# Graph network on one core: scales from a bound, halves written in the dense stages, turning by transpositions

## The diff under test

Three things are changed. The scales of all three passes are made once, in the preparation, from the greatest magnitude of x, the weights' absolute column sums, the biases and the cap on the degree. The halves of passes 2 and 3 and their rows of the table are then written unit by unit inside the dense stages, by ScalarE, VectorE and a queue of SyncE, which also takes the table's stores of pass 1. The turning is two transpositions a pair; the scale is taken out by ScalarE's copy, and VectorE adds the two halves in two operations. The hardware loops of the dense stages are unrolled. The diff, cut:

```diff
-def stagger(eng, stages, count):
+def stagger(stages, count):
     depth = max(k for k, _ in stages)
...
+    for s in range(count + depth):
         for k, body in stages:
-            if low <= k <= high:
-                body(s - k, (odd - k) % 2)
...
-    with eng.Fori(early // 2, count // 2) as i:
-        for odd in range(2):
-            step(2 * i + odd, odd, 0, depth)
...
+            if 0 <= s - k < count:
+                body(s - k, (s - k) % 2)
@@ prepare, TensorE @@
+                            if c == CHUNKS - 2:
+                                pe.wait_ge(abs_made, 1)
+                                for m in range(2):
+                                    nc.tensor.matmul(ps_tile[:, m:m + 1], abs_gcn[:, H * m:H * m + H], ones[:, 0:1],
+                                                     start=True, stop=True)
+                                nc.tensor.matmul(ps_tile[:, 2:3], abs_1, ones[0:F, 0:1], start=True,
+                                                 stop=True).then_inc(sums_made, 1)
+                        pe.wait_ge(worst, 1)
+                        nc.tensor.transpose(ps_tile[0:1, P:2 * P], top[:, :], ident[:, :]).then_inc(spread, 1)
                         pe.wait_ge(win_ready, 1)
...
                         last.then_inc(deg_made, 1)
+                        pe.wait_ge(x_most, 1)
+                        nc.tensor.matmul(ps_tile[:, 3:4], ones[0:1, :], bits[:, 0:1].bitcast(F32), start=True,
+                                         stop=True).then_inc(x_sent, 1)
+                        pe.wait_ge(first_most, 1)
+                        for m in range(2):
+                            nc.tensor.matmul(ps_tile[0:1, 2 * P:2 * P + F], most[:, m:m + 1], abs_fuse[:, m, :],
+                                             start=m == 0, stop=m == 1)
...
+                        pe.wait_ge(powers, 1)
+                        nc.tensor.matmul(ps_tile[:, 5:5 + 3 * PASSES], ones[0:1, :],
+                                         bits[:, 2 * PASSES:5 * PASSES].bitcast(F32), start=True,
+                                         stop=True).then_inc(powers_sent, 1)
@@ prepare, VectorE @@
+                        dve.wait_ge(x_loaded, 16)
+                        for u in range(UNITS):
+                            last = nc.vector.tensor_reduce(
+                                tops[:, u:u + 1], X[:, UB * u:UB * u + UB, :].rearrange("p a b -> p (a b)"), AX,
+                                ALU.max, apply_absolute_value=True)
+                        chain.link(last)
+                        nc.vector.tensor_reduce(top[:, :], tops[:, :], AX, ALU.max).then_inc(worst, 1)
                         dve.wait_ge(masks_read, CHUNKS)
...
                                                 ALU.subtract).then_inc(win_ready, 1)
-                        dve.wait_ge(x_loaded, 16)
-                        for u in range(UNITS):
-                            nc.vector.tensor_reduce(
-                                tops[:, u:u + 1], X[:, UB * u:UB * u + UB, :].rearrange("p a b -> p (a b)"), AX,
-                                ALU.max, apply_absolute_value=True)
+                        dve.wait_ge(spread, 1)
+                        nc.vector.tensor_reduce(bits[:, 0:1].bitcast(F32), ps_tile[0:1, P:2 * P], AX,
+                                                ALU.max).then_inc(x_most, 1)
                         dve.wait_ge(deg_made, 1)
...
+                        chain.link(nc.vector.tensor_scalar(most[:, 4:5], ps_tile[:, 3:4], math.sqrt(MAXDEG + 1), None,
+                                                           ALU.mult))
+                        chain.link(nc.vector.scalar_tensor_tensor(most[:, 0:2], ps_tile[:, 0:2], most[:, 4:5],
+                                                                  abs_b[:, 0:2], ALU.mult, ALU.add))
...
+                        dve.wait_ge(powers_sent, 1)
+                        nc.vector.tensor_copy(scales[:, :], ps_tile[:, 5:5 + 3 * PASSES])
@@ Parts: the old scale chain goes, new functions @@
+            def __init__(self, tag, nth, units):
+                self.table, self.nth, self.units = tables[nth], nth, units
...
+            def high(self, act, u):
+                own = self.own(u)
+                nc.scalar.activation(HL[:, own, 0:F], Hf[:, own, :], ACT.Copy,
+                                     scale=scale(self.nth)).then_inc(self.hi_made, 1)
+            def low(self, dve, u):
+                own = self.own(u)
+                dve.wait_ge(self.hi_made, u + 1)
+                nc.vector.scalar_tensor_tensor(HL[:, own, F:2 * F], Hf[:, own, :], scale(self.nth), HL[:, own, 0:F],
+                                               ALU.mult, ALU.subtract).then_inc(self.low_made, 1)
+            def store(self, eng, u):
+                own = self.own(u)
+                eng.wait_ge(self.low_made, u + 1)
+                eng.dma_start(self.table.rearrange("(p h) f -> p h f", p=P)[:, own, :],
+                              HL[:, own, :]).then_inc(self.table_written, 16)
...
+        def halves(turned):
+            whole = turned[:, 0:2 * P].rearrange("p (a f) -> p a f", f=2 * F)
+            return whole[:, :, 0:F], whole[:, :, F:2 * F]
@@ Finish.shift @@
-                    nc.vector.tensor_tensor(part, Hf[:, own, :], sums.rearrange("p (a f) -> p a f", f=F),
-                                            ALU.add).then_inc(added, 1)
+                    high, low = halves(sums)
+                    chain.link(nc.vector.tensor_tensor(part, Hf[:, own, :], high, ALU.add))
+                    nc.vector.tensor_tensor(part, part, low, ALU.add).then_inc(added, 1)
@@ turning @@
-        def merge_parts(to, sums_t):
+        def turn_parts(to, sums_t):
             for c in range(2):
-                mm = nc.tensor.matmul(to[:, F * c:F * c + F], sums_t[:, P * c:P * c + P], merge[:, :], start=True,
-                                      stop=True)
+                mm = nc.tensor.transpose(to[:, P * c:P * c + P], sums_t[:, P * c:P * c + P], ident[:, :])
             return mm
@@ first_sum, VectorE and ScalarE (later_sum alike) @@
-                            add_pair(pair, ps_node[:, 0:2 * F], True).then_inc(added, 1)
+                            high, low = halves(ps_node)
+                            nc.vector.tensor_tensor(pair_rows(pair), pair_rows(pair), high, ALU.add) \
+                                .then_inc(half_added, 1)
+                            dve.wait_ge(half_added, e + 1)
+                            nc.vector.tensor_tensor(pair_rows(pair), pair_rows(pair), low, ALU.add).then_inc(added, 1)
...
-                            nc.scalar.activation(sums_t[:, e % 3, :], ps_out[:, 0:DP], ACT.Copy).then_inc(copied, 1)
+                            nc.scalar.activation(sums_t[:, e % 3, :], ps_out[:, 0:DP], ACT.Copy,
+                                                 scale=undo(0)).then_inc(copied, 1)
@@ later_sum: entry @@
-                            if t == 2:
-                                parts.wait_table(sp)
...
-                        parts.tensor(pe)
...
-                                if t == 0 and h % parts.CUT == 0:
-                                    pe.wait_ge(parts.low_made, h // parts.CUT + 1)
...
-                        parts.scalar(act)
...
-                        parts.vector(dve)
@@ gcn_dense (mlp of the messages alike) @@
-                            dve.wait_ge(out_made, u + 1)
-                            nc.vector.tensor_reduce(
-                                tops[:, bass.ds(u, 1)],
-                                Hf[:, bass.ds(UB * u, UB), :].rearrange("p j f -> p (j f)"), AX, ALU.max,
-                                apply_absolute_value=True)
-                        stagger(dve, [(3, elu), (4, leave), (2, negative)], UNITS)
+                        def low(u, c):
+                            parts.low(dve, u)
+                        stagger([(3, elu), (5, low), (4, leave), (2, negative)], UNITS)
...
+                        def high(u, c):
+                            act.wait_ge(out_made, u + 1)
+                            parts.high(act, u)
+                        stagger([(1, copy), (3, exp), (2, linear), (4, high)], UNITS)
...
+                    @block.sync
+                    def _(sp):
+                        for u in range(UNITS):
+                            parts.store(sp, u)
```

More of the change, by code:

```diff
@@ L18 @@
 import functools
+import math
 from contextlib import ExitStack
@@ L71 @@
 BANK = 512
+PASSES = 3
 MAXCOUNT = 16
@@ L267, in build, with scale, undo, undo_rows @@
         trash = sb("trash", [P, 1], F32)
+        def scale(nth):
+            return scales[:, nth:nth + 1]
+        def undo(nth):
+            return scales[:, PASSES + nth:PASSES + nth + 1]
+        def undo_rows(nth):
+            return scales[:, 2 * PASSES + nth:2 * PASSES + nth + 1]
         def prepare():
@@ L322, in prepare @@
                     nc.sbuf_tensor("bad", [P, 6], F32) as bad, nc.sbuf_tensor("sums", [1, 6], F32) as sums, \
```

(109 more changed lines are left out.)

79 lines of the change are left out of this document (50 added, 29 removed).

## The computation

```python
def gcn(h, W, b):                      # norm = dinv[src] * dinv[dst]
    m = (h @ W)[src] * norm[:, None]
    return segment_sum(m, dst, num_segments=N) + b
h = concatenate([elu(gcn(X[:, :32], W_nuc, b_nuc)), elu(gcn(X[:, 32:], W_surf, b_surf))], axis=1)
x = layernorm(x + softmax(gcn(h, W_fuse, b_fuse), axis=1))
y = mlp3(x[src], WM1, bM1, WM2, bM2, WM3, bM3)        # 64 -> 128 -> 128 -> 64, relu
z = segment_sum(y, dst, num_segments=N)
x = layernorm(x + mlp3(concatenate([x, z], axis=-1), WU1, bU1, WU2, bU2, WU3, bU3))
```

## Where the time went without the edit

| | |
|---|---|
| time, median of 3 runs | 2089.12 us (2088.06 to 2090.53) |
| the profiled execution | 2092.67 us, of which its span 2090.9 us |
| busy: TensorE, VectorE, ScalarE, GpSimd | 90%, 57%, 43%, 55% of the span |
| preparation, to the end of the halves | 0 to 129 us |
| pass 1 | 131 to 826 us |
| convolution, dense | 826 to 930 us |
| pass 2, with the softmax | 933 to 1436 us |
| message network, dense | 1436 to 1517 us |
| pass 3 | 1519 to 1992 us |
| update network and output | 1992 to 2091 us |
| GpSimd, mean of one gather of 128 rows | 1.05 us, 1032 of them |

### One profiled run, no edit

One profiled execution on the slowest core, in us unless ns is written; L12 is line 12 of the kernel. 1 busy time (PEld: TensorE's weight loads), 2 busy tenths in 40 slices (PEclk: granted clock), 3 DMA queues, 4 the chain that ended last, 5 costly groups with the idle time before them and its releaser, 6 DMA issues. The chain is left out here.

```text
span 2090.9 us, 42386 instructions
## 1 busy us (share of the span) xinstructions
PE 1882.6 (90%) x17277; PEld 1657.6 (79%) x17277; DVE 1199.2 (57%) x2265; ACT 908.3 (43%) x1880; POOL 1154.9 (55%) x1115
## 2 busy tenths in 40 slices
PE   0139999999999999979999999995979999999996
PEld 0129999999999997767998898984769999999964
DVE  5779999999999994662435534445521111111158
ACT  6559999999999995640000000002210000000043
POOL 3256666666666660105777777760047777777510
PEclk9989999999999999989999999997989999999998
DMA  4335555555555553018877787850088787877402
GB/s 117 104 124 203 204 211 195 209 204 203 203 199 207 204 202 127 0 54 338 311 292 288 277 312 274 296 184 0 0 336 318 288 309 286 308 300 294 185 14 48
DMA packets 73836, 430.20 MB, mean 206 GB/s; under 512 B 33879, under 2 KB 38000, under 8 KB 58928
## 3 DMA queue, kind: packets, MB, share of 16 engines
q1 hardware_dynamic: 35600, 377.48, 46.0%
q0 software_dynamic: 35024, 40.44, 7.3%
q10 hardware_dynamic: 3024, 9.64, 1.1%
HBM read 289.40 MB, written 138.07 MB: 204 GB/s over the span
## 5 line engine op out<-in xcount | busy, mean ns | idle before, releaser
L903 POOL DMA_INDIRECT rows<-table_dram,row_idx x1032 | 1086.7, 1053 | 567.6 <-issue 296.2
L1309 PE MATMUL ps_sum<-region,HL 128*128 128x256 fp8e4 x7644 | 885.9, 275 | 10.1 <-DMA region<-counts_dram 5.1
L1309 PEld LDWEIGHTS ps_sum<-region,HL 128*128 128x128 f16 x7644 | 746.4, 99 | 96.6 <-DMA region<-counts_dram 5.3
L1175 PE MATMUL ps_out<-region,HL 128*128 128x256 fp8e4 x3822 | 623.1, 273 | 2.3 <-ACT sums_t L1112 1.8
L1158 ACT ACTIVATE region<-ps_cnt 128x392 uint16<-128x392 f32 x1248 | 608.2, 517 | 36.5 <-PE ps_cnt L1196 25.9
L1196 PE MATMUL ps_cnt<-hot_k,hot_l 128*128 128x196 bf16 x2496 | 562.5, 251 | 19.0 <-DVE hot_k L1056 16.4
L1175 PEld LDWEIGHTS ps_out<-region,HL 128*128 128x128 f16 x3822 | 355.4, 98 | 35.4 <-issue 6.7
L1334 ACT ACTIVATE sums_t<-ps_sum 128x256 f32<-128x256 f32 x78 | 29.9, 383 | 764.6 <-PE ps_sum L1309 720.4
L911 DVE TENSOR_TENSOR hot_g<-rel,iota_k 128x512 f16<-128x512 f16 x258 | 108.6, 423 | 328.3 <-PE ps_g L941 321.7
L1056 DVE TENSOR_TENSOR hot_k<-hot_b,weight 128x1600 bf16<-128x1600 bf16 x312 | 293.9, 982 | 0.0
L1196 PEld LDWEIGHTS ps_cnt<-hot_k,hot_l 128*128 128x128 bf16 x2496 | 247.4, 100 | 38.9 <-DVE hot_k L1056 14.2
(11 more groups left out here) (191 smaller groups left out, 1317.1 us busy)
## 6 DMA issues: line engine op xcount, KB each, us to landing
region<-counts_dram SPq DMA_DIRECT2D x76, 3136.0 KB
counts_dram<-region SPq DMA_DIRECT2D x39, 3136.0 KB, 10.1
rows<-table_dram,row_idx POOLq DMA_INDIRECT x1032
table_dram<-HL ACTq DMA_DIRECT2D x21, 448.0 KB, 7.5
out_dram<-X SPq DMA_DIRECT2D x13, 224.0 KB
region<-row_first_in SPq DMA_DIRECT2D x1, 832.0 KB, 4.7
region<-edge_rows_in,row_of POOLq DMA_INDIRECT x25, 3.7
region<-edge_rows_in SPq DMA_DIRECT2D x1, 345.0 KB
```

The lines of the kernel that those rows point to most:

```text
L903: nc.gpsimd.indirect_dma_start(out=rows[:, TB * k + i, :], out_offset=None, in_=self.table, in_offset=bass.IndirectOffsetOnAxis(ap=row_idx ...
L1175: mm = nc.tensor.matmul(ps_out[:, 0:DP], HL[:, h, :], counts8[buffer(j)][:, h, :], start=h == 0, stop=h == NB - 1, skip_group_check=True)
L1309: mm = nc.tensor.matmul(ps_sum[:, t % 2, 0:DP], HL[:, h, :], counts8[slot(t)][:, h, :], start=h == 0, stop=h == NB - 1)
```

## Forecast, written ahead of the run

TensorE was taken to set the pace of the summing passes, with VectorE becoming the slower engine in pass 1. The terms 20 + 8 - 1.5 - 2 - 3 gave about 21 us faster, 2068 us (2053 to 2081, 8 times in 10).

## On the chip

The kernel now needs 1.5% less time.

The changed kernel takes 2061.2 us (2060.5 to 2064.3, 4 runs), the kernel before beside it 2089.8 us: a ratio of 0.985 (95% interval 0.983 to 0.987), 28.6 us less. The profiled executions differ by a little more, spans of 2090.9 and 2059.3 us, 31.6 us, since the profiled execution of the kernel before was 2.9 us above its median.

The account below looks back on a forecast made before the run.

Parts of the forecast that it names:

- a pair saves 0.2 us: Passes 2 and 3: transpositions save TensorE about 0.2 us a pair, 10 us a pass, 20 us in all.
- the saving of a turn: Turning of a pair's sums: 0.17 to 0.28 us less of PE, taken as 0.2.
- Its lower bound: Low end of the estimated PE saving a pair: 0.17 us, of 0.17 to 0.28.
- The entries save 4 us each: Entries of passes 2 and 3: 4.77 us chain goes, less about 1 us for last halves; 8 us together.
- the chain from the maximum to the first sum: At the entries of passes 2 and 3: 4.77 us, predicted to go away.
- Pass 1 gains nothing: Pass 1: VectorE, nearly full, gets two additions for each one and becomes the slower engine; 2 us later.
- The preparation costs 3 us: Ahead of pass 1: maxima of x before the degrees and a chain for the bounds; 3 us more.
- The end of pass 2 costs 1.5 us: End of pass 2, a chain on VectorE: a further addition costs some 1.5 us.
- The dense stages are unchanged: Dense stages: halves take the absolute maximum's slot on VectorE; TensorE stays the slower engine.
- a risk only, 8 us at the strongest: Stage starts: unrolled loops cost some 8 us fetching instructions, within the 2095 us case; slower by over 0.2%: chance 0.08.

## Review

### Why the time fell by 28.6 us, and what the prediction had right

The prediction said 2068 us, 21 us faster; it is 2061.2. The main cause: since the tables of passes 2 and 3 are written in the dense stages ahead, GpSimd's gather of rows and the load of the third pair's counts start with the pass, and not some 15 us behind its first matmul. That shortens the third pair of each pass from 18.9 and 18.6 us to 11.6, 14.2 us together. Before, the two streams started together and filled the transfers (414 to 424 GB/s in the windows from 960 to 976 us); TensorE waited 2.2 us for counts and 2.9 for rows, and the matmuls behind the second wait took 1.35 us longer; the granted clock was 0.64 from 972 to 976 us and 0.93 in the 4 us behind. With only the halves and tables put back to the passes' entries the kernel took 2079.6 us, 18.4 more, 16.8 of it in the third pairs. With the tables left early, and two added waits that made gather and load late, the third pairs took 18.2 and 17.6 us; with either wait alone at most 12.9. The second cause is the turning by transpositions, 13.1 us in the other pairs of the two passes. Then come the entries, 6.2 us, and the unrolled loops, 3 to 4 us in the output stage.

**TensorE sets the pace of passes 2 and 3, and a pair saves 0.2 us: right in kind, the size was too large.** A plain pair's period fell from 11.54 to 11.37 us, 0.17 us. The prediction took 20 us for the two passes; the intervals other than the third fell by 13.1 us, and with the transpositions alone in the old kernel by 9.9. The mis-sized term was the saving of a turn, for two reasons. Its lower bound was the true measure: 0.39 us from the turn's start to the next matmul's, against 0.22 us after, which makes 17 us for 98 turns. And the saving was taken to stay at every turn. Where gathered sums are copied one behind the other, TensorE waits for ScalarE's next copy in any case, and a shorter turn only makes that wait longer: these waits grew from 12.1 to 16.4 us. With the matrix put back, and the copies as long as after the change (473 ns against 383 before), they were 12.5 us.

**The entries save 4 us each, since the chain from the maximum to the first sum goes away: near in pass 3, not shown in pass 2.** Both fell by 3.1 us against the kernel before. In pass 3 that is borne out: 19.8 to 21.2 us in the three kernels with the chain, 16.7 to 18.2 in the seven without. In pass 2 it is not: with only the loops unrolled, or only the transpositions, and the chain in place, the entry took 20.1 and 20.5 us, and without the chain 16.6 to 20.7. And the step stopped at the first matmul. It left out what starts with the tables, the gather, 15.9 us behind the first matmul before and 0.6 after, and the load of the third pair's counts. That missing term is 14.2 us, half of the measured gain. The trace of the kernel before had it in TensorE's waits for transfers, 5.1 us for counts and 4.8 for rows in both passes, which the prediction doesn't mention.

**Pass 1 gains nothing, since VectorE becomes the slower engine: right in the time, the engine was another.** It took 688.8 us from its first count matmul to its last sum, against 687.8; the prediction had 2 us more. With the transpositions alone it took 687.9, and with the matrix put back 689.9. TensorE's saved time came back as waits for ScalarE's copies, 11.7 us against 1.8, and 2.0 with the matrix put back. VectorE did fill up, its idle time before its largest one-hot operation went from 17.7 to 8.3 us, but TensorE didn't wait for it more: both traces have 2.3 us of waits for the one-hot matrices (`hot_k`) within the pass.

**The preparation costs 3 us: right**, 2.0 us.

**The end of pass 2 costs 1.5 us: right.** From the last pair that is summed by matrices to the message network's first matmul it took 23.4 us against 22.3; the network behind it was 0.7 us shorter.

**The dense stages are unchanged, since TensorE stays the slower engine there: right for those that write halves.** The dense convolution, with pass 1's last turns, took 1.6 us more, but the runs put that down to the turning: with the matrix put back and the halves still written there it took 106.0 us, as before, and with the transpositions alone and no halves 107.3.

**The unrolled loops were taken as a risk only, 8 us at the strongest: wrong.** No run shows such a cost. They are a gain of 3 to 4 us, in the output stage, where VectorE sets the pace (5.29 us a unit, without a pause). Unrolled alone in the old kernel, that stage fell from 98.2 to 94.0 us and the time to 2085.8, against 2091.7 beside it. In six looped units two chained steps waited 0.15 to 0.17 us each, 1.9 us of the 4.2.

The errors offset one another: 7 us too many for the turns, 2 us too many for the entries, 14 us left out behind the entries, 3 us left out at the end. That the forecast came within 7 us is partly luck: half of the gain has a cause that it doesn't name.

On how the stores and loads share the transfers, the Trainium skill (DMA: Bandwidth & Descriptors, Queues, rings and completion order) says that each DMA engine takes turns, packet by packet, among the queues that have work. The traces agree that streams share: a 448 KB store of the table at a pass's entry landed after 25.1 us (median), with one load of counts held back after 9.9, and a 224 KB store in the dense stages after 1.9. How small a share a store gets beside loads of 3136 KB, only these rows tell.

What stays open: which instructions of the entry of pass 2 are waited for. After the change TensorE idles 6.1 us there, put down to its own sequencer, and the gap from the last dense matmul to the first sum was 4.2 to 10.2 us over the kernels run, 2 to 3 us of it without a cause that a run isolates.

### What to carry to other kernels

When something that later transfers wait for is written earlier, count not only the chain to the first matmul but when each dependent stream starts, and how many of them become overdue together. A wait that orders transfers may be a shield: with the tables written at the entries, taking away the wait that held back the third pair's load cost 41 us. For small instructions in a full TensorE queue take the distance between starts, not durations, and look at what the freed engine will wait for next. Where an engine sets a stage's pace, look for its chained steps inside hardware loops.

### What the runs showed of the hardware

- Two streams of transfers that started late, the gather and a load of counts, cost TensorE 6 to 7 us in the third pair, where one cost at most 1.3: 18.2 and 17.6 us for the third pair against 12.4 and 12.5 (gather late) and 11.6 and 12.9 (load late).
- With both streams late, a wait of 4.15 us by TensorE was followed by a granted clock of 0.69 in the window from 972 to 976 us (1.00 in the 4 us before), and 48 matmuls took 7.07 us instead of 5.40: 1.7 us on top of the wait.
- A float32 matmul of 128x128 by 128x64 is recorded as two PE instructions (588 for 294 products), a float32 transposition as one (294); the four instructions of a turn took 0.39 us to the next matmul's start, the two transpositions 0.22 us.
- A ScalarE copy of 128x256 float32 with a scale read from SBUF took 473 ns on average, with no such scale 383 ns (78 of each).
- Chained steps of VectorE in a hardware loop showed 0.15 to 0.17 us of wait where the unrolled ones showed none.
